# A GRU recurrence: both parts of the input split in one step of GpSimd, behind the step's own work

**Trace summary.** The page is one execution under the profiler, slowest core; times in us unless marked ns, Lnnn a source line. Parts: engine busy times, 40 slices in busy tenths (PEclk is TensorE's granted clock), DMA queues, the critical chain, the costliest instruction groups (busy, mean ns, idle before and its releaser), DMA issues. The chain is left out here.

```text
span 2070.2 us, 86393 instructions
## 1 busy us (share of the span) xinstructions
PE 1851.1 (89%) x32542; PEld 1364.7 (66%) x32542; DVE 1265.7 (61%) x5543; ACT 1120.1 (54%) x4105; POOL 378.6 (18%) x1398
## 2 busy tenths in 40 slices
PE   8877998999989999999887898989898999999876
PEld 4234464454635546455556898989898989889775
DVE  6454483645737366373243777777777777777776
ACT  0342736546364463636553565656566666656554
POOL 3000000000000000000000434343434333333335
PEclk7788999999999999999989796979797989879557
DMA  6122204132041321303123000000000000000002
GB/s 197 66 67 71 71 19 111 50 78 82 10 109 42 82 78 31 99 16 75 70 62 108 1 1 0 0 0 0 0 0 0 0 0 0 0 0 0 0 0 82
DMA packets 103527, 86.76 MB, mean 42 GB/s; under 512 B 15616, under 2 KB 90496, under 8 KB 103440
## 3 DMA queue, kind: packets, MB, share of 16 engines
q1 hardware_dynamic: 101392, 84.38, 14.1%
q10 hardware_dynamic: 1664, 1.18, 0.2%
q0 software_dynamic: 384, 0.01, 0.0%
HBM read 60.20 MB, written 21.00 MB: 39 GB/s over the span
## 5 line engine op out<-in xcount | busy, mean ns | idle before, releaser
L1255 PE MATMUL bank_pair_A<-moving,rep 128*128 128x16 f16 x8192 | 328.1, 172 | 63.7 <-DVE moving L1492 60.7
L1255 PEld LDWEIGHTS bank_pair_A<-moving,rep 128*128 128x128 f16 x8192 | 267.3, 99 | 93.0 <-DVE moving L1492 77.7
L1255 PE MATMUL bank_pair_C<-moving,rep 128*128 128x16 f16 x8192 | 321.1, 171 | 0.0
L1255 PE MATMUL bank_pair_B<-moving,rep 128*128 128x16 f16 x8192 | 321.1, 171 | 0.0
L1351 ACT ACTIVATE r_gate<-r_pre 128x16 f32<-128x16 f32 x512 | 110.5, 216 | 292.6 <-DVE r_pre L1442 292.6
L1255 PEld LDWEIGHTS bank_pair_C<-moving,rep 128*128 128x128 f16 x8192 | 265.6, 99 | 0.0
L1255 PEld LDWEIGHTS bank_pair_B<-moving,rep 128*128 128x128 f16 x8192 | 265.5, 98 | 0.0
L1242 PE MATMUL bank_pair_D<-x_part,w_in 128*128 128x256 f16 x1536 | 207.3, 282 | 7.9 <-ACT gi_rz L1378 5.3
L1137 POOL TENSOR_TENSOR x<-x,w_in 128x512 f32<-128x512 f32 x8 | 10.2, 1272 | 958.6 <-DMA w_in<-w_in 958.6
L1442 DVE TENSOR_REDUCE r_pre<-bank_pair_A 128x16 f32<-128x32 f32 x512 | 98.3, 192 | 132.7 <-PE bank_pair_A L1255 131.6
L834 ACT ACTIVATE probs<-bank_pair_A 128x1024 f32<-128x1024 f32 x128 | 131.0, 1024 | 89.4 <-PE bank_pair_A L598 89.0
(11 more groups left out here) (260 smaller groups left out, 3627.7 us busy)
## 6 DMA issues: line engine op xcount, KB each, us to landing
rep<-parts SPq DMA_DIRECT2D x256, 64.0 KB
parts<-parts SPq DMA_DIRECT2D x48, 256.0 KB, 2.1
q_rep<-parts SPq DMA_DIRECT2D x32, 256.0 KB, 4.8
k_rep<-parts SPq DMA_DIRECT2D x64, 128.0 KB, 2.9
w_in<-in_x_dram SPq DMA_DIRECT2D x8, 512.0 KB, 4.0
x<-in_x_dram SPq DMA_DIRECT2D x8, 512.0 KB, 4.0
parts<-parts SPq DMA_DIRECT2D x32, 128.0 KB, 2.6
out_dram<-res SPq DMA_DIRECT2D x16, 256.0 KB, 2.0
```

The costliest lines, as they stand in the source:

```text
L1255: last = nc.tensor.matmul(ps[part][:, o:o + 2 * B], w[:, k, (first + c) * P:(first + c) * P + P], moving[j % 2][:, k, :, :].rearrange("p s ...
```

**Timings so far.**

| | before |
| --- | --- |
| time, median of 3 runs | 2082.01 us (2072.1 to 2084.09) |
| the profiled execution | 2072.1 us |
| its span | 2070.2 us |
| busy in the span: PE, DVE, ACT, POOL | 89%, 61%, 54%, 18% |
| 1200 to 1400 us, of 200 us: PE, DVE, ACT, POOL busy | 187.62, 145.60, 122.49, 74.32 us |
| 1360.75 to 1374.71 us (plain steps): granted clock | 0.50 |
| 1401 to 1410 us (steps with products): granted clock | 1.00 |

**Task.**

```python
def cell(h, x):
    gi = x @ W_ih + b_ih
    gh = h @ W_hh + b_hh
    i_r, i_z, i_n = jnp.split(gi, 3, axis=-1)
    h_r, h_z, h_n = jnp.split(gh, 3, axis=-1)
    r = jax.nn.sigmoid(i_r + h_r)
    z = jax.nn.sigmoid(i_z + h_z)
    n = jnp.tanh(i_n + r * h_n)
    h_new = (1.0 - z) * n + z * h
    return (h_new, h_new)
xs = jnp.swapaxes(inputs, 0, 1)
_, hs = jax.lax.scan(cell, initial_state, xs)
...
x = x + _L2_cond_ref(cond_2048, x, L2_cond_W_ih, L2_cond_W_hh, L2_cond_b_ih, L2_cond_b_hh)
```

**Change tried.**

`split` made the high part in the even step (`j == 0`) of a pair and the low part in the odd one, each between `input_n` and the rest of the step. Now it is called once for a pair, behind the whole even step, and makes both parts, the low one after a wait for the high one. Other engines pass a function that does nothing.

```diff
-        def blocks(eng, step, product):
+        def blocks(eng, step, split, product):
             with eng.Fori(0, BLOCKS - 1) as blk:
                 with eng.Fori(0, PLAIN // BODY) as k:
                     for j in range(BODY):
-                        step(blk * TB + k * BODY + j, j, blk, True, k)
+                        step(blk * TB + k * BODY + j, j, blk, True)
+                        if j == 0:
+                            split(blk + 1, k)
...
-            def split(blk, k, j):
+            def split(blk, k):
                 src = xT[:, bass.ds(k, 1), :, bass.ts(blk, TB)].rearrange("p o b t -> p (o b) t")
                 hi, lo = (x_part[:, n, bass.ds(k, 1), :, :].rearrange("p o b t -> p (o b) t") for n in range(2))
-                if j == 0:
-                    nc.gpsimd.tensor_copy(hi, src).then_inc(x_hi, 1)
-                else:
-                    pool.wait_ge(x_hi, blk * DC + k + 1)
-                    nc.gpsimd.tensor_tensor(lo, src, hi, ALU.subtract).then_inc(x_lo, 1)
+                nc.gpsimd.tensor_copy(hi, src).then_inc(x_hi, 1)
+                pool.wait_ge(x_hi, blk * DC + k + 1)
+                nc.gpsimd.tensor_tensor(lo, src, hi, ALU.subtract).then_inc(x_lo, 1)
...
-            def step(step, j, blk, begins=False, k=None):
+            def step(step, j, blk, begins=False):
                 pool.wait_ge(lo_done, step * 2 + 4)
                 input_n(step + 1)
-                if k is not None:
-                    split(blk + 1, k, j)
                 pool.wait_ge(x_add, step + 2)
                 nc.gpsimd.tensor_tensor(unscaled[:, :, :], state[j % 2][:, :, :], unit[:, :, :], ALU.mult).then_inc(h_un, 1)
```

More of the change, by code:

```diff
@@ L1277, in step, with nothing @@
                 gate(pZ, Z, 1, K_B).then_inc(z_ps, 1)
+            def nothing(*_):
+                pass
             def product(blk, m, j, is_n):
@@ L1324, in _ @@
             last.then_inc(begun, 1)
-            blocks(pe, step, product)
+            blocks(pe, step, nothing, product)
         @block.scalar
@@ L1400, in _ @@
                 seed(0, kind, part)
-            blocks(act, step, product)
+            blocks(act, step, nothing, product)
         @block.vector
@@ L1514, in nothing, with step @@
                 pass
-            blocks(dve, step, nothing)
+            blocks(dve, step, nothing, nothing)
         @block.gpsimd
         def _(pool):
-            def split(blk, k, j):
+            def split(blk, k):
                 src = xT[:, bass.ds(k, 1), :, bass.ts(blk, TB)].rearrange("p o b t -> p (o b) t")
                 hi, lo = (x_part[:, n, bass.ds(k, 1), :, :].rearrange("p o b t -> p (o b) t") for n in range(2))
-                if j == 0:
-                    nc.gpsimd.tensor_copy(hi, src).then_inc(x_hi, 1)
-                else:
-                    pool.wait_ge(x_hi, blk * DC + k + 1)
-                    nc.gpsimd.tensor_tensor(lo, src, hi, ALU.subtract).then_inc(x_lo, 1)
+                nc.gpsimd.tensor_copy(hi, src).then_inc(x_hi, 1)
+                pool.wait_ge(x_hi, blk * DC + k + 1)
+                nc.gpsimd.tensor_tensor(lo, src, hi, ALU.subtract).then_inc(x_lo, 1)
             def input_n(step):
                 nc.gpsimd.tensor_copy(n_terms[:, :, 2, :], gi_n[:, bass.ds(step, 1), :, :].rearrange("p o c b -> p (o c) b")).then_inc(n_in, 1)
-            def step(step, j, blk, begins=False, k=None):
+            def step(step, j, blk, begins=False):
                 pool.wait_ge(lo_done, step * 2 + 4)
                 input_n(step + 1)
-                if k is not None:
-                    split(blk + 1, k, j)
                 pool.wait_ge(x_add, step + 2)
@@ L1564, in _ @@
             input_n(0)
-            blocks(pool, step, product)
+            blocks(pool, step, split, product)
 def block_attention(nc, sem, sb, out, pA, pB, pC, pD, xT, ident, wkT, woT, block_sums, norm, w_in):
```

**Predicted.** The prediction took a plain step as a serial loop between TensorE, VectorE and ScalarE. A pair of 6.79 + 0.12 + 0.39 = 7.30 us, 0.33 us more, times 28 is 9 us: 2090 us, range 2076 to 2101.

**After the run.** The kernel now needs 0.52% more time.

| | before | after |
| --- | --- | --- |
| time, median of 20 runs | 2076.34 us (2072.1 to 2084.09) | 2088.03 us (2080.91 to 2094.75) |
| ratio | 1 | 1.0052 (95% interval 1.0041 to 1.0063) |
| profiled execution, span | 2070.2 us | 2084.4 us |
| eight plain steps (third block) | 27.91 us | 28.41 us |
| a pair of plain steps | 6.98 us | 7.13 us (even 3.70, odd 3.43) |

The change makes the kernel slower by 0.52% by the ratio, some 10.8 us; the two medians are 11.7 us apart. The two spans differ by 14.2 us, but 4.1 us of that lie ahead of the recurrence, in code that the change does not touch: the first step's copy of `n_terms` starts at 1139.49 us before and at 1143.60 us after, and a second trace of the kernel before has 1144.82 us. Another 2.3 us lie behind the recurrence, and the second trace of before has them too. Only the recurrence is to be compared.

A forecast was written before the change was run, and what follows sets the result against it.

The forecast's parts named there:

- That the chain does not wait for GpSimd's work: Plain steps: GpSimd is idle for over 1 us of a step of about 3.5 us, so it can only hinder VectorE.
- The SUBTRACT's hold on the low part of the state: Even plain step: the low part, starting inside the SUBTRACT, ends near 1370.54 instead of 1370.15, adding 0.39 us a pair.
- The CAST's hold on z_new: Even plain step: the CAST, now behind the block sum, holds z_new as the block sum did, 0.12 us a pair.
- The strongest way to end slower: Even plain step: an earlier SUBTRACT also catches high part and state; 0.87 us a pair over 6.79 with the CAST's hold.
- The other side: Plain steps: without a SUBTRACT hold the pair falls to 6.79 to 6.91 us, gaining 2 to 5 us, about 2078 us.

**Why the prediction was right, and where it was not.**

The prediction gave 2090 us with a range of 2076 to 2101, and 9 us lost; 2088.03 us and 10.8 us (by the ratio; 11.7 by the medians) were measured. The direction and its main mechanism held. That the numbers came so close is luck, twice: one term too many and one missing term nearly cancelled, and the time was added to 2082.01 us, the median of three runs, which lies 5.7 us over the median of 20.

**The main cause.** Behind the even step's work, GpSimd's SUBTRACT of 0.7 us starts 1.93 us after that step's copy, and VectorE's low part of the state starts 0.21 us later. It has two SBUF inputs and ends only when the SUBTRACT has ended: 0.53 us instead of 0.17, in each of the 28 pairs of plain steps (a pair is an even and an odd step), and TensorE waits for it. This hold also goes with a lower clock of TensorE in the steps behind, which costs more than the hold itself: between two traces of each kernel the plain steps take 4.1 us more and the steps with products 6.3 us more. With the SUBTRACT alone moved behind the even step the kernel took 2093.94 us (ratio 1.0077); with the CAST alone moved, 2071.35 us (0.9965); with the whole change, but a one-element product in the SUBTRACT's place, 2071.17 us (0.9963). The loss follows the SUBTRACT.

**That the chain does not wait for GpSimd's work, which can only get in VectorE's way:** right. GpSimd still waits 1.06 us ahead of its next copy.

**The SUBTRACT's hold on the low part of the state, 0.39 us a pair:** right in kind; it was 0.36 us in all 28 pairs, and the odd step, which has no part of the split any more, became free (3.43 us instead of 3.51), as said.

**The CAST's hold on z_new, 0.12 us a pair: this step failed.** z_new is a VectorE product that the new state needs. The prediction laid the CAST 1.54 us behind the step's copy, 0.09 us ahead of z_new, and took over the hold that the block sum had caused. In the kernel after, the CAST starts 1.33 to 1.35 us behind the copy in 27 of 28 pairs: the block sum ended 0.09 us earlier than laid out, and the CAST's record starts 0.05 us ahead of that end instead of 0.05 behind it. A held instruction ends 0.02 to 0.04 us behind the GpSimd instruction, so it loses by how early it starts in it. z_new started 0.25 to 0.29 us into the CAST of 0.40 us and would have ended with it anyway: 0.17 us, nothing lost. In the first pair alone the CAST came at 1.57 us, z_new started 0.04 us into it and took 0.38 us. So the hold exists and the place was wrong. The pair came to 3.70 + 3.43 = 7.13 us instead of 7.30, of which the CAST's hold is 0.12, and the plain steps cost 4.1 us, not 9.

**The strongest way to end slower, a SUBTRACT some 0.1 us earlier that catches the high part and the state too, about 2101 us:** did not come, by a hair. The SUBTRACT did start 0.19 us earlier than laid out, with the CAST. But without its own hold z_new ended 0.12 us earlier as well, and the high part started 0.07 to 0.12 us ahead of the SUBTRACT and the state from 0.04 us ahead to 0.01 us behind. Neither was held. In the kernel before, VectorE's high part and the block sum met in the odd step in the same way: starting 0.01 to 0.02 us behind the block sum it sometimes stayed at 0.16 to 0.17 us and sometimes took 0.30 to 0.32. So the state stayed free by a margin of some 0.02 us, which the prediction had no ground to expect: that is luck too. With the SUBTRACT 0.11 us ahead of the high part, as when it alone was moved, the high part took 0.58 us.

**The term that was missing: TensorE's clock.** The prediction left the steps with products alone. They cost 6.3 us more. TensorE runs the plain steps at a granted clock of 0.50, and when the products begin, the clock came up in the first product step of a block or only in the third; such a late block costs 1.87 us. There were 2 and 1 of 7 in two traces of before and 4 and 5 in two of after. With the SUBTRACT alone moved all 7 were late (two of them by one step instead of two), with the CAST alone moved none, and without the SUBTRACT 2, by one step each. The runs say the same without a count: the mean granted clock was 0.881 to 0.887 in 59 runs of before, 0.873 to 0.882 in 35 of after, 0.872 to 0.875 in 5 with the SUBTRACT alone moved, and 0.884 to 0.887 in 10 of the change without the SUBTRACT. With filler matmuls in the plain steps of the kernel before, the clock was 1.00 in all steps that had them but the first pair, no block was late, and the kernel took 2066.44 us. With the same fillers on the kernel after, two blocks were late, and in the other five the change cost 0.69 us a block. So what the hold takes from VectorE, TensorE pays twice: as a wait, and by a clock that comes up late.

What decides in one block stays open. With half of the holds, in the steps near the products or far from them, the same 2 blocks were late and the times agree (0.9998 and 1.0003 of before), so it is not the waits right ahead. The sum of the waits does not order the kernels either: in a pair (even and odd step) TensorE waits 0.64 + 0.61 us for VectorE without the SUBTRACT, with 2 blocks late, and 0.61 + 0.75 us with the CAST alone moved, with none; before it is 0.73 + 0.76, after 0.96 + 0.61, with the SUBTRACT alone moved 1.14 + 0.61. Whether it is TensorE's load over the whole stretch, the moment at which the products begin or something else was not told apart.

**The other side, about 2078 us if the SUBTRACT does not hold VectorE:** did not come. With the SUBTRACT replaced by a one-element product the pair was 3.38 + 3.43 = 6.81 us, inside the 6.79 to 6.91 said for that side, and the plain steps gave back 5.0 us against before, with the product steps unchanged (574.6 us). That its time was 2071.17 us and not 2078 is mostly the base: the runs of before beside it had 2077.38 us, not 2082.

The lock has a page. The Trainium skill, page "SBUF — State Buffer", section "SBUF: two separate sides", says that VectorE and GpSimd share a pair of ports as an exclusive lock, which a VectorE instruction with two SBUF inputs and a GpSimd instruction that reads SBUF take for a whole instruction, whoever starts first. The trace agrees: the low part of the state took 0.53 us instead of 0.17, and where the state's write started within 0.04 us of the SUBTRACT it stayed at 0.17 us, and the SUBTRACT took 0.68 to 0.71 us in 27 of 28 pairs instead of 0.67.

On the clock, the Trainium skill, page "TensorE: Matmul & The Clock Gate", section "What's actually happening", says that the throttled clock is the default and activity releases it. The trace agrees in kind: the granted clock was 0.50 in plain steps with waits and 1.00 in the same steps with fillers.

**What to carry to other kernels.**

Off the critical path, a GpSimd instruction is priced by which VectorE instruction it meets: lay its interval over VectorE's two-input SBUF instructions and take each one that starts inside it as ending with it. Charge the time by which that is later than its own unheld end; one that would end there anyway costs nothing. Take the starts from a trace of the new order where you can: here 0.2 us decided whether the CAST cost anything, and some 0.02 us whether the state was caught. Long ones belong where VectorE reads PSUM or one input, as ahead of the step's own work here; short ones may stand where they end together with what they meet. And where TensorE's clock is at its low level, a further wait can cost more than itself, as the SUBTRACT's did here: look at how many steps the clock takes to come up in the stage behind.

**What the runs showed that I had not expected.**

- Half of the change is worth having: with the CAST alone behind the even step, 2071.35 us, 0.9965 of before.
- Work that nobody reads made the kernel faster: eight matmuls of 256 columns in each plain step, 2066.44 us, 0.9943 of before. Of the 10.7 us between the medians the first product steps, 3.33 instead of 4.1 us, give some 5.4, and that no block is late gives 2.8 more against the mean of two traces; the rest was not looked into.
- An added loop over the same plain steps made every second product step 3.45 us instead of 3.35, and every second step of the last block 3.37 instead of 3.45; why was not looked into.
- In unchanged code ahead of the recurrence, two traces of the kernel before differ by 5.3 us (first copy at 1139.49 and at 1144.82 us), half of the effect of the change: one profile's span does not measure such a change.
